# One maximum and one exponential over a pair of PSUM score banks in an attention kernel

## The chip, the cores and the metric

The kernel runs on one core of a Trainium2 chip. The metric is the device time of one execution in microseconds; lower is better. An execution is one launch over the whole input. The engines are TensorE (PE, and PEld for its weight loads), VectorE (DVE), ScalarE (ACT), GpSimd (POOL) and SyncE (SP); each runs its own list of instructions in order, and they wait for each other by semaphores.

## What is computed

The input `x` is 32 batches of 128 rows of 128 numbers. Two decoder layers run over it; each is self-attention, cross-attention against a context, and a mixture-of-experts block. The first layer's expert block holds a third attention of its own. Every attention has 16 heads of 8 numbers, so the score matrix of one head and batch is 128 x 128.

```python
x = x + _L0_attn_ref(_layernorm(x), ...)              # window mask of 64
x = x + _L0_xattn_ref(_layernorm(x), ctx, ctx, ...)   # no mask
x = x + _L0_ffn_ref(_layernorm(x), ...)               # causal attention inside, then 16 experts, top 2
x = x + _L1_attn_ref(_layernorm(x), ...)              # causal, rotary positions
x = x + _L1_xattn_ref(_layernorm(x), ctx, ctx, mask, ...)  # mask on keys
x = x + _L1_ffn_ref(_layernorm(x), ...)               # 8 experts, top 2
# in each attention, per batch and head:
attn = jax.nn.softmax(q @ k.T * scale + mask, axis=-1)
out = attn @ v
```

## The kernel before

Five attention layers (L0_attn, L0_xattn, L0_ffn's attention, L1_attn, L1_xattn) are run as a software pipeline over the 32 batches of each layer. The first three form one segment, the last two another; after each segment comes an expert phase. A turn `t` of the loop handles different batches at different steps: NORM (layer norm of batch `e`), PROJECT (transposition of the normed rows into `xT`, then K, V and Q of batch `a`), ROW_MAX (row-wise scores and their maxima of batch `c`), KEYS (key-wise scores and exponentials of batch `k`), FINISH (probabilities times V, division, output projection of batch `f`), and in L0_ffn and L1_xattn the router steps. Each engine's body lists its instructions for one turn in a fixed order, written by hand.

Scores are computed twice. The row-wise ones go to two PSUM banks, `rowmax_bank`, from which VectorE takes the negated maximum of each row and head. These maxima are transposed (L549), cast to `negmaxT` (L885), moved by a DMA into `shift_rows`, and added by a small matmul (the shift matmul) to the key-wise scores in the two banks of `score_bank`. ScalarE's exponential then writes the probabilities. A bank holds 512 numbers per partition, which is four heads. A batch has 16 heads, so four groups (`gr`), run as two pairs: each pair fills both banks. TensorE waits for both maxima or both exponentials of a pair before it fills the banks again:

```python
apart(pe, ..., (max_done, 4 * g + 2 * pair))     # row_scores
after(pe, exp_done, 4 * g + 2 * pair)            # key_scores
```

TensorE's turn in order: row scores of pair 0 (batch `c`), probabilities times V (`f`), transposition of the normed rows (`a`, L502), key scores of pair 0 (`k`), row scores of pair 1 (`c`), transposition of the PV result (L514), K, V and Q products (`a`), in router turns the transposition of the router's rows (L540), transposition of `att` (L543), key scores of pair 1 (`k`), transposition of the maxima (`c`, L549), output projection, router products.

The K product waits for `xT`, which ScalarE copies out of PSUM (L669, or L666 with a scale and a bias in L0_ffn). In the layers with cross-attention K and V are made from the context, but the wait stands before them all the same. The transposition of `att`, and that of the router's rows, wait for VectorE's `att` (L873), which follows the reciprocal `rden` (L870):

```python
after(pe, xT_done, ag + 1)
...
after(pe, att_done, fg + 1 if f is not None else B * (un + 1))
```

In each turn VectorE's `stats` and `r_stats` (layer norm statistics, the second for the router) are turned by L824 and L829 into `meanvar` and `r_meanvar`.

Of the kernel before, what the change touches and what calls it, by code (L numbers as in the profile page):

```python
# [26 lines left out]
F32 = mybir.dt.float32  # L27
# [58 lines left out]
def build(nc, x_in, ctx_in, keymask_in, weights_in, cols_in, out_bias_in, router_in, pack0_in, pack1_in,  # L86
# [5 lines left out]
    with ExitStack() as ctx:  # L92
# [55 lines left out]
        attT = sb("attT", [128, 2, S])  # L148
        bank = [ctx.enter_context(nc.psum_tensor(f"bank{i}", [128, 512], F32)) for i in range(8)]
        rowmax_bank, score_bank, o_bank, ot_bank, kv_bank, misc_bank = (  # L150
# [272 lines left out]
        def _(pe):  # L423
            def mm(dst, lhsT, rhs, first=True, last=True):
                return pe.matmul(dst, lhsT, rhs, start=first, stop=last)  # L425
# [10 lines left out]
            def row_scores(n, b, g, p, pair):  # L436

                st, groups = STAGES[n], (2 * pair, 2 * pair + 1)
                apart(pe, *([(negmaxT_done, g)] if pair == 0 else []),
                      *([(keyrow_done, b + 1)] if pair == 0 and st["mask"] == "keys" else []),  # L440
                      (max_done, 4 * g + 2 * pair))
                if st["mask"] is not None:
                    for gr in groups:
                        if st["mask"] == "keys":
                            mm(rowmax_bank[gr % 2][:], ones_bf[:, 0:128],
                               keyrow_bf[:, p, :].unsqueeze(1).to_broadcast([128, PER, S]), last=False)
                        else:
                            mm(rowmax_bank[gr % 2][:], ident_bf[:], masks[:, mask_of(st)[0], :], last=False)
                for gr in groups:
                    if pair == 0 and gr == 0:  # L450
                        after(pe, k_masked_done, g + 1)
                        after(pe, q_bf_done, g + 1)
                    mm(rowmax_bank[gr % 2][:], q_bf[GROUP_ROWS[gr], p, :], k_masked[GROUP_ROWS[gr], p],
                       first=st["mask"] is None).then_inc(rowmax_ps, 1)

            def key_scores(n, b, g, p, pair):
# [3 lines left out]
                if st["mask"] is not None:  # L460
                    for gr in groups:
                        if st["mask"] == "keys":
                            mm(score_bank[gr % 2][:], keyrow_bf[:, p, :], ones_bf[:], last=False)
                        else:
                            mm(score_bank[gr % 2][:], ident_bf[:], masks[:, mask_of(st)[1], :], last=False)
                if pair == 0:
                    after(pe, k_rows_done, g + 1)
                    after(pe, q_rows_done, g + 1)
                for gr in groups:
                    mm(score_bank[gr % 2][:], k_rows[GROUP_ROWS[gr], p, :], q_rows[GROUP_ROWS[gr], p],  # L470
                       first=st["mask"] is None, last=False)
                if pair == 0:
                    after(pe, shift_in[p], (b // 2 + (B // 2 * n + 1)) * 16)
                for gr in groups:
                    one = slice(32 * gr, 32 * gr + 1)
                    mm(score_bank[gr % 2][:], ones_bf[one, 0:128], shift_rows[one, p], first=False) \
                        .then_inc(score_ps, 1)
# [155 lines left out]
        def _(act):  # L633
            col = lambda i: cols[:, i:i + 1]

            def attention(segment):
                def exponential(kg, kp, gr):
                    after(act, score_ps, 4 * kg + gr + 1)
                    if gr == 0:
                        after(act, pv_ps, kg - 1)  # L640
                    act.activation(probs[:, kp, PER * gr:PER * gr + PER, :], score_bank[gr % 2][:],  # L641
                                   ACT.Exp, scale=SCALE).then_inc(exp_done, 1)

                def body(n_, t, par):
# [17 lines left out]
                    if a is not None:  # L662
# [7 lines left out]
                        ins.then_inc(xT_done, 1)  # L670
                    if k is not None:
                        exponential(kg, kp, 1)
                    if a is not None:
# [34 lines left out]
                    if k is not None:  # L708
                        exponential(kg, kp, 2)
                    if k is not None:  # L710
                        exponential(kg, kp, 3)
                    if a is not None and not rope_:
# [55 lines left out]
        def _(dve):  # L768
# [9 lines left out]
            def attention(segment):  # L778
                def body(n_, t, par):
# [9 lines left out]

                    def maximum(gr):  # L790
                        after(dve, rowmax_ps, 4 * cg + gr + 1)
                        if gr == 0:
                            after(dve, negmaxT_ps, cg - 1)
                        dve.tensor_reduce(negmax[:, cp, PER * gr:PER * gr + PER],  # L794
                                          rowmax_bank[gr % 2][:].rearrange("p (h k) -> p h k", k=S),
                                          X_AXIS, ALU.max, negate=True).then_inc(max_done, 1)
                    if c is not None:
# [14 lines left out]
                    if r is not None:  # L812
# [4 lines left out]
                        dve.bn_stats(r_stats[:, rp, :], rows_of[:, r, :]).then_inc(r_stats_done, 1)  # L817
                    if c is not None:
                        maximum(1)
                    if e is not None:  # L820
# [56 lines left out]
                    if c is not None:  # L877
                        maximum(2)
                        maximum(3)
                    if c is not None:  # L880
# [440 lines left out]
```

## Time and profile before

| | |
|---|---|
| median of 3 runs | 2004.54 us (2000.77 to 2011.44) |
| the profiled execution | 2002.93 us |
| its span, from first to last instruction | 2001.0 us |
| its mean granted TensorE clock | 0.939 of full |
| PE busy | 1670.2 us (83%) |
| DVE busy | 1062.3 us (53%) |
| ACT busy | 867.9 us (43%) |
| POOL busy | 746.5 us (37%) |

The span is what the trace covers; the time has 1.9 us more around it. Busy times are sums over stages with different limits, so a share says little about one stage. In the span L0_attn fills roughly 30 to 320 us, L0_xattn 320 to 551, L0_ffn's attention 551 to 840, the first expert phase follows, L1_attn fills 1060 to 1370, L1_xattn 1370 to 1690, and the second expert phase comes last.

### The profile page before, as it was taken

To read this page: it belongs to the slowest core of one execution; us is meant where nothing else is said; L and a number is where in the kernel's file an instruction comes from. 1 tells how busy PE (TensorE), PEld (TensorE's weight loads), DVE (VectorE), ACT (ScalarE), POOL (GpSimd) and SP (SyncE) were. 2 spreads that over 40 slices of the span, in tenths; PEclk is the share of its full clock that TensorE was granted. 3 is DMA by queue.
4 is the path that set the end of the run, shared out by engine and by line. 5 is a ranking of instruction groups with operands and counts; after the bars stand their busy time and mean duration, and the time that the engine had idled before them with its cause. 6 is when DMAs were issued, how large, how long until landed. Compare 5 with 4: busy or idle time off the path is not lost. (4 is left out here: it accounts for less than half of the span.)

```text
span 2001.0 us, 47696 instructions
## 1 busy us (share of the span) xinstructions
PE 1670.2 (83%) x13476; PEld 899.6 (45%) x13476; DVE 1062.3 (53%) x3440; ACT 867.9 (43%) x2062; POOL 746.5 (37%) x1254
## 2 busy tenths in 40 slices
PE   5999999888899999939978888889888888499920
PEld 2444444444444444417744444444444444277710
DVE  2455556666667777742235565655677776500023
ACT  1444445555555555434414444444444444244400
POOL 2222222333335665530034444442355555300056
PEclk7999999999999999969979898989999999699965
DMA  3000002323300000035610000000000000255522
GB/s 116 28 30 28 32 27 64 82 80 84 82 13 13 15 15 14 16 92 151 182 45 15 12 12 13 14 11 9 11 21 20 19 20 16 69 144 152 146 74 75
DMA packets 100444, 103.14 MB, mean 52 GB/s; under 512 B 13552, under 2 KB 78480, under 8 KB 100112
## 3 DMA queue, kind: packets, MB, share of 16 engines
q1 hardware_dynamic: 92176, 85.42, 14.9%
q0 software_dynamic: 8192, 16.79, 2.9%
q8 instruction: 38, 0.62, 0.1%
q14 instruction: 38, 0.31, 0.1%
HBM read 55.38 MB, written 46.14 MB: 51 GB/s over the span
## 5 line engine op out<-in xcount | busy, mean ns | idle before, releaser
L641 ACT ACTIVATE probs<-bank 128x512 f32<-128x512 f32 x640 | 365.3, 597 | 357.3 <-PE bank L425 357.3
L794 DVE TENSOR_REDUCE negmax<-bank 128x4 f32<-128x512 f32 x640 | 421.5, 679 | 36.2 <-PE bank L425 32.2
L425 PE MATMUL bank<-q_rows,k_rows 32*128 32x512 f32 x1280 | 367.6, 651 | 0.0
L1169 POOL DMA_INDIRECT moved<-expert_out,index x128 | 125.0, 976 | 465.6 <-DMA expert_out<-rows_out 329.0
L425 PE MATMUL bank<-masks,ident_bf 128*128 128x512 bf16 x768 | 237.5, 392 | 40.1 <-DVE negmaxT L885 35.9
L1202 POOL TENSOR_TENSOR k_masked<-kT,group_head 128x512 bf16<-128x512 f32 x160 | 166.5, 1040 | 193.7 <-ACT kT L688 188.8
L653 ACT ACTIVATE o_sb<-bank 128x512 f32<-128x512 f32 x160 | 95.5, 597 | 269.6 <-PE bank L425 269.6
L425 PE MATMUL bank<-probs,v_aug 128*9 128x128 f32 x5120 | 175.4, 279 | 5.9 <-ACT probs L641 1.5
L870 DVE RECIPROCAL rden<-bank 128x16 f32<-128x16 f32 x160 | 41.2, 257 | 247.8 <-PE bank L514 247.1
L745 ACT ACTIVATE hidden<-bank,pack 128x512 f32<-128x512 f32 x156 | 106.4, 687 | 148.4 <-PE bank L425 147.8
L425 PE MATMUL bank<-k_masked,q_bf 32*128 32x512 bf16 x640 | 127.9, 394 | 50.3 <-ACT q_bf L719 26.7
L1230 POOL DMA_INDIRECT expert_in<-sent,dest x128 | 132.2, 1033 | 73.6 <-POOL sent L1227 52.3
L885 DVE CAST negmaxT<-bank 16x128 bf16<-16x128 f32 x160 | 44.6, 279 | 213.8 <-PE bank L549 213.8
L1093 DVE TENSOR_TENSOR rows_out<-bank,pack 128x512 f32<-128x512 f32 x39 | 27.0, 692 | 238.0 <-PE bank L425 238.0
L425 PEld LDWEIGHTS bank<-q_rows,k_rows 32*128 32x128 f32 x1280 | 97.6, 186 | 121.4 <-issue 117.4
L425 PEld LDWEIGHTS bank<-probs,v_aug 128*9 128x9 f32 x5120 | 127.3, 92 | 46.4 <-issue 38.4
L425 PE MATMUL bank<-rowsT,pack 128*128 128x512 f32 x312 | 145.1, 609 | 3.6 <-issue 1.9
L425 PE MATMUL bank<-pack,hidden 128*128 128x128 f32 x1248 | 146.3, 276 | 0.0
L425 PEld LDWEIGHTS bank<-pack,hidden 128*128 128x128 f32 x1248 | 143.4, 193 | 1.0 <-issue 1.0
L425 PE MATMUL bank<-shift_rows,ones_bf 1*128 1x512 bf16 x640 | 124.1, 381 | 0.0
L425 PEld LDWEIGHTS bank<-masks,ident_bf 128*128 128x128 bf16 x768 | 68.5, 107 | 120.2 <-issue 117.0
L425 PE MATMUL bank<-xT,weights 128*128 128x128 f32 x640 | 118.6, 285 | 2.5 <-ACT xT L669 2.1
(167 smaller groups left out, 2540.1 us busy)
## 6 DMA issues: line engine op xcount, KB each, us to landing
expert_in<-hidden SPq DMA_DIRECT2D x32, 520.0 KB
tile_rows<-expert_in SPq DMA_DIRECT2D x55, 256.0 KB, 3.7
pack<-in_pack SPq DMA_DIRECT2D x39, 320.0 KB, 3.1
pack<-in_pack SPq DMA_DIRECT2D x39, 258.0 KB, 3.0
expert_out<-rows_out SPq DMA_DIRECT2D x39, 256.0 KB, 3.3
expert_in<-hidden SPq DMA_DIRECT2D x32, 256.0 KB
ctxT<-in_ctx SPq DMA_DIRECT2D x64, 64.0 KB
shift_rows<-negmaxT SPq DMA_DIRECT2D x160, 4.0 KB
```

Source lines behind the costliest of these rows:

```text
L425: return pe.matmul(dst, lhsT, rhs, start=first, stop=last)
L641: act.activation(probs[:, kp, PER * gr:PER * gr + PER, :], score_bank[gr % 2][:], ACT.Exp, scale=SCALE).then_inc(exp_done, 1)
L653: act.activation(o_sb[:, fp].rearrange("p j q -> p (j q)"), o_bank[:], ACT.Copy) \
L745: act.activation(hidden[:, p, f, 0:R], bank[f][:, 0:R], ACT.Gelu, bias=pack1[:, p, F + f:F + f + 1]).then_inc(gelu_done, 1)
L794: dve.tensor_reduce(negmax[:, cp, PER * gr:PER * gr + PER], rowmax_bank[gr % 2][:].rearrange("p (h k) -> p h k", k=S), X_AXIS, ALU.max, ne ...
L870: dve.reciprocal(rden[:, fp, :].unsqueeze(2), per_head[:, :, HD:HD + 1]).then_inc(rden_done, 1)
L885: dve.tensor_copy(negmaxT[:, cp, :], rowmax_bank[1][0:H, NEGMAX_COLS]).then_inc(negmaxT_done, 1)
L1093: dve.tensor_tensor(rows_out[:, p, 0:blocks, :], (o_bank, kv_bank)[p][:, 0:128 * blocks].rearrange("p (r d) -> p r d", d=D), pack2[:, p, F ...
L1169: pool.indirect_dma_start(out=moved[l][:, p, k, :], out_offset=None, in_=eout[l], in_offset=bass.IndirectOffsetOnAxis(ap=index[l][:, p, k: ...
L1202: pool.tensor_tensor(k_masked[:, ap], kT[:, ap, :].unsqueeze(1).to_broadcast([128, PER, S]), head_of_row, ALU.mult).then_inc(k_masked_done, 1)
L1230: pool.indirect_dma_start(out=xin[layer_of[wn]], out_offset=bass.IndirectOffsetOnAxis(ap=dest[:, wp, q:q + 1].bitcast(U32), axis=0), in_=s ...
```

## The change

The eight single PSUM tensors become two tensors of two banks, `row_pair` and `key_pair`, and four single banks. The row maxima of a pair of groups are taken by one VectorE instruction over both banks, and the exponentials of a pair by one ScalarE instruction over both. Each waits for the scores of both banks and raises its semaphore by 2, so the counts for which others wait stay as they are. The joint instruction of the first pair stands where the first of the two stood.

```diff
-        bank = [ctx.enter_context(nc.psum_tensor(f"bank{i}", [128, 512], F32)) for i in range(8)]
+        row_pair, key_pair = (ctx.enter_context(nc.psum_tensor(n, [128, 2, 512], F32)) for n in ("row_pair", "key_pair"))
+        single = [ctx.enter_context(nc.psum_tensor(f"bank{i}", [128, 512], F32)) for i in range(4, 8)]
+        bank = [pair[:, i, :] for pair in (row_pair, key_pair) for i in range(2)] + [x[:] for x in single]
...
-                def exponential(kg, kp, gr):
-                    after(act, score_ps, 4 * kg + gr + 1)
-                    if gr == 0:
+                def exponential(kg, kp, pair):
+                    after(act, score_ps, 4 * kg + 2 * pair + 2)
+                    if pair == 0:
                         after(act, pv_ps, kg - 1)
-                    act.activation(probs[:, kp, PER * gr:PER * gr + PER, :], score_bank[gr % 2][:],
-                                   ACT.Exp, scale=SCALE).then_inc(exp_done, 1)
+                    act.activation(probs[:, kp, HALF * pair:HALF * pair + HALF, :].rearrange("p h s -> p (h s)"),
+                                   key_pair[:].rearrange("p g c -> p (g c)"),
+                                   ACT.Exp, scale=SCALE).then_inc(exp_done, 2)
...
                         ins.then_inc(xT_done, 1)
-                    if k is not None:
-                        exponential(kg, kp, 1)
                     if a is not None:
                         rope_ = STAGES[an]["rope"]
...
                     if k is not None:
-                        exponential(kg, kp, 2)
-                    if k is not None:
-                        exponential(kg, kp, 3)
+                        exponential(kg, kp, 1)
...
-                    def maximum(gr):
-                        after(dve, rowmax_ps, 4 * cg + gr + 1)
-                        if gr == 0:
+                    def maximum(pair):
+                        after(dve, rowmax_ps, 4 * cg + 2 * pair + 2)
+                        if pair == 0:
                             after(dve, negmaxT_ps, cg - 1)
-                        dve.tensor_reduce(negmax[:, cp, PER * gr:PER * gr + PER],
-                                          rowmax_bank[gr % 2][:].rearrange("p (h k) -> p h k", k=S),
-                                          X_AXIS, ALU.max, negate=True).then_inc(max_done, 1)
+                        dve.tensor_reduce(negmax[:, cp, HALF * pair:HALF * pair + HALF],
+                                          row_pair[:].rearrange("p g (h k) -> p (g h) k", k=S),
+                                          X_AXIS, ALU.max, negate=True).then_inc(max_done, 2)
...
                         dve.bn_stats(r_stats[:, rp, :], rows_of[:, r, :]).then_inc(r_stats_done, 1)
-                    if c is not None:
-                        maximum(1)
...
                     if c is not None:
-                        maximum(2)
-                        maximum(3)
+                        maximum(1)
```

The lists of TensorE, GpSimd and SyncE keep their order. On ScalarE this is one turn of the first segment before the change; `bank` is any single PSUM bank, and the names in brackets are the semaphores waited for:

```order
L653 ACTIVATE o_sb<-bank 128x512 [waits oT_ps,pv_ps]
L657 ACTIVATE v_aug<-bank 128x16x8 [waits pv_ps]
L641 ACTIVATE probs<-bank 128x512 [waits pv_ps,score_ps]
L669 ACTIVATE xT<-bank 128x128 [waits kv_ps,xT_ps]
L641 ACTIVATE probs<-bank 128x512 [waits score_ps]
L688 ACTIVATE kT<-bank,cols 128x128 [waits k_masked_done,kv_ps]
L692 ACTIVATE q_bf<-bank,cols 128x128 [waits rowmax_ps,q_ps]
L697 ACTIVATE attT<-bank,cols 128x128 [waits y_ps,attT_ps]
L641 ACTIVATE probs<-bank 128x512 [waits score_ps] x2
L714 ACTIVATE k_rows<-bank,cols 128x128 [waits score_ps]
```

And the same turn of ScalarE in the changed kernel, whose line numbers are up to three higher or one lower:

```order
L656 ACTIVATE o_sb<-bank 128x512 [waits oT_ps,pv_ps]
L660 ACTIVATE v_aug<-bank 128x16x8 [waits pv_ps]
L643 ACTIVATE probs<-key_pair 128x1024 [waits pv_ps,score_ps]
L672 ACTIVATE xT<-bank 128x128 [waits kv_ps,xT_ps]
L689 ACTIVATE kT<-bank,cols 128x128 [waits k_masked_done,kv_ps]
L693 ACTIVATE q_bf<-bank,cols 128x128 [waits rowmax_ps,q_ps]
L698 ACTIVATE attT<-bank,cols 128x128 [waits y_ps,attT_ps]
L643 ACTIVATE probs<-key_pair 128x1024 [waits score_ps]
L713 ACTIVATE k_rows<-bank,cols 128x128 [waits score_ps]
```

The second group's exponential now stands, as part of the joint one, ahead of `xT` instead of behind it. On VectorE this is the part of a router turn of L0_ffn from the first maximum to `att`, before the change (BN_AGGR writes the mean and variance from the statistics):

```order
L794 TENSOR_REDUCE negmax<-bank 128x4
L811 BN_STATS stats<-x_all 128x6
L817 BN_STATS r_stats<-h_all 128x6
L794 TENSOR_REDUCE negmax<-bank 128x4
L824 BN_AGGR meanvar<-stats 128x2
L829 BN_AGGR r_meanvar<-r_stats 128x2
L834 TENSOR_TENSOR placed<-place,onehot 128x32
```

And there in the changed kernel:

```order
L793 TENSOR_REDUCE negmax<-row_pair 128x8
L810 BN_STATS stats<-x_all 128x6
L816 BN_STATS r_stats<-h_all 128x6
L821 BN_AGGR meanvar<-stats 128x2
L826 BN_AGGR r_meanvar<-r_stats 128x2
L831 TENSOR_TENSOR placed<-place,onehot 128x32
```

The second maximum no longer stands between the statistics and the instructions that read them.

## Rows read from the trace of the kernel before

**Rows 1.** The page's slices of the span: granted clock, in tenths.
```profile
PEclk7999999999999999969979898989999999699965
```

**Rows 2.** Groups by line, whole span: busy us, mean ns, idle before and releaser.
```profile
L641 ACT ACTIVATE probs<-bank 128x512 f32<-128x512 f32 x640 | 365.3, 597 | 357.3 <-PE bank L425 357.3
...
L678 ACT ACTIVATE raw<-bank 128x256 f32<-128x256 f32 x32 | 12.3, 384 | 37.6 <-PE bank L425 37.6
...
L794 DVE TENSOR_REDUCE negmax<-bank 128x4 f32<-128x512 f32 x640 | 421.5, 679 | 36.2 <-PE bank L425 32.2 <-issue 2.6
...
L870 DVE RECIPROCAL rden<-bank 128x16 f32<-128x16 f32 x160 | 41.2, 257 | 247.8 <-PE bank L514 247.1
...
L838 DVE TENSOR_REDUCE r_row<-placed 128x1 f32<-128x16 f32 x128 | 15.7, 164 | 2.2
```

**Rows 3.** Timeline of a turn of L0_xattn: start, length, instruction, idle before.
```profile
451.64 0.38 PE L425 MATMUL bank<-shift_rows,ones_bf 1*128 1x512 bf16 x2
...
452.05 0.60 ACT L641 ACTIVATE probs<-bank 128x512 f32<-128x512 f32 x1 [0.73 <-PE bank L425]
452.55 0.27 ACT L669 ACTIVATE xT<-bank 128x128 f32<-128x128 f32 x1
...
452.89 0.30 PEld L425 LDWEIGHTS bank<-ctxT,weights 128*128 128x128 f32 x2 [0.52 <-issue]
```

**Rows 4.** Groups by line in L0_xattn, 320 to 551 us.
```profile
L425 PEld LDWEIGHTS bank<-ctxT,weights 128*128 128x128 f32 x62 | 9.2, 188 | 17.0 <-issue 17.0
...
L543 PEld LDWEIGHTS bank<-ident,att 128*128 128x128 f32 x32 | 4.6, 144 | 0.0
```

**Rows 5.** Timeline of a turn of L0_attn.
```profile
206.37 0.27 ACT L669 ACTIVATE xT<-bank 128x128 f32<-128x128 f32 x1
...
206.94 0.30 PEld L425 LDWEIGHTS bank<-xT,weights 128*128 128x128 f32 x2
...
207.97 0.14 PEld L543 LDWEIGHTS bank<-ident,att 128*128 128x128 f32 x1 [0.28 <-DVE att L873]
```

**Rows 6.** Timeline of a turn of L0_ffn.
```profile
606.81 0.45 ACT L666 ACTIVATE xT<-bank,cols 128x128 f32<-128x128 f32 x1
...
607.46 0.30 PEld L425 LDWEIGHTS bank<-xT,weights 128*128 128x128 f32 x2
...
608.42 0.14 PEld L540 LDWEIGHTS bank<-ident,r_x 128*128 128x128 f32 x1 [0.21 <-issue]
```

**Rows 7.** Timeline of two turns of L1_attn.
```profile
1200.97 0.27 ACT L669 ACTIVATE xT<-bank 128x128 f32<-128x128 f32 x1
...
1201.57 0.53 PEld L425 LDWEIGHTS bank<-xT,weights 128*128 128x128 f32 x4
...
1211.03 0.27 ACT L669 ACTIVATE xT<-bank 128x128 f32<-128x128 f32 x1
...
1211.68 0.53 PEld L425 LDWEIGHTS bank<-xT,weights 128*128 128x128 f32 x4
```

**Rows 8.** Groups by line in L1_attn, 1060 to 1370 us.
```profile
L543 PEld LDWEIGHTS bank<-ident,att 128*128 128x128 f32 x29 | 4.2, 143 | 0.0
```

**Rows 9.** Timeline of a turn of L1_xattn.
```profile
1437.42 0.27 ACT L669 ACTIVATE xT<-bank 128x128 f32<-128x128 f32 x1
...
1438.07 0.30 PEld L425 LDWEIGHTS bank<-ctxT,weights 128*128 128x128 f32 x2
...
1439.03 0.14 PEld L540 LDWEIGHTS bank<-ident,r_x 128*128 128x128 f32 x1 [0.21 <-issue]
```

**Rows 10.** Timeline of VectorE in a turn of L0_ffn.
```profile
650.93 0.29 DVE L817 BATCH_NORM_STATS2 r_stats<-h_all 128x6 f32 x1
...
651.82 0.15 DVE L829 BATCH_NORM_AGGREGATE r_meanvar<-r_stats 128x2 f32<-128x6 f32 x1
...
653.17 0.09 DVE L855 MATCH_VALUE_LOAD topi<-r_row 128x8 f32 x1 [0.17 <-DVE r_row L852]
```

**Rows 11.** Timeline of L1_attn, the third `xT` after the first of rows 7.
```profile
1235.75 0.27 ACT L669 ACTIVATE xT<-bank 128x128 f32<-128x128 f32 x1
```

More of the change, by code:

```diff
@@ L444, in row_scores @@
                         if st["mask"] == "keys":
-                            mm(rowmax_bank[gr % 2][:], ones_bf[:, 0:128],
+                            mm(rowmax_bank[gr % 2], ones_bf[:, 0:128],
                                keyrow_bf[:, p, :].unsqueeze(1).to_broadcast([128, PER, S]), last=False)
                         else:
-                            mm(rowmax_bank[gr % 2][:], ident_bf[:], masks[:, mask_of(st)[0], :], last=False)
+                            mm(rowmax_bank[gr % 2], ident_bf[:], masks[:, mask_of(st)[0], :], last=False)
                 for gr in groups:
@@ L452, in row_scores @@
                         after(pe, q_bf_done, g + 1)
-                    mm(rowmax_bank[gr % 2][:], q_bf[GROUP_ROWS[gr], p, :], k_masked[GROUP_ROWS[gr], p],
+                    mm(rowmax_bank[gr % 2], q_bf[GROUP_ROWS[gr], p, :], k_masked[GROUP_ROWS[gr], p],
                        first=st["mask"] is None).then_inc(rowmax_ps, 1)
@@ L462, in key_scores @@
                         if st["mask"] == "keys":
-                            mm(score_bank[gr % 2][:], keyrow_bf[:, p, :], ones_bf[:], last=False)
+                            mm(score_bank[gr % 2], keyrow_bf[:, p, :], ones_bf[:], last=False)
                         else:
-                            mm(score_bank[gr % 2][:], ident_bf[:], masks[:, mask_of(st)[1], :], last=False)
+                            mm(score_bank[gr % 2], ident_bf[:], masks[:, mask_of(st)[1], :], last=False)
                 if pair == 0:
@@ L469, in key_scores @@
                 for gr in groups:
-                    mm(score_bank[gr % 2][:], k_rows[GROUP_ROWS[gr], p, :], q_rows[GROUP_ROWS[gr], p],
+                    mm(score_bank[gr % 2], k_rows[GROUP_ROWS[gr], p, :], q_rows[GROUP_ROWS[gr], p],
                        first=st["mask"] is None, last=False)
@@ L475, in key_scores @@
                     one = slice(32 * gr, 32 * gr + 1)
-                    mm(score_bank[gr % 2][:], ones_bf[one, 0:128], shift_rows[one, p], first=False) \
+                    mm(score_bank[gr % 2], ones_bf[one, 0:128], shift_rows[one, p], first=False) \
                         .then_inc(score_ps, 1)
```

## The prediction

> **What bounds the kernel now.** I began with the page's slices: TensorE's clock is granted at or near full nearly throughout the attention layers, with small dents in the second half [rows 1]. In each turn of these layers TensorE runs one fixed list in order; a wait in it delays all that follows, and the next turn too. So the question for an edit on VectorE or ScalarE is whether TensorE waits for what it moves.
>
> ScalarE's exponentials are the largest group on that engine, 640 of 597 ns, but the group was idle 357.3 us before them, released by TensorE: ScalarE has time to spare, it waits for scores. VectorE is idle 247.8 us before the reciprocals that lead to `att`, for TensorE too [rows 2]. That says nothing yet about what is queued behind an exponential. So I read the timeline of one turn in each layer, around the transposed activations `xT`, which stand between the first and the second exponential and which TensorE needs before its K, V and Q products.
>
> In L0_xattn [rows 3] the two shift matmuls that finish the score banks 0 and 1 are shown as one 0.38 us stretch, as long as one of them, so both banks are ready together. The exponential starts at 452.05, `xT` at 452.55 (0.10 before the exponential's end), and ends at 452.82. The K weight load comes at 452.89, 0.07 later, after 0.52 us of idling. So in this layer TensorE already waits for `xT`. Summed over the layer, that weight load has 17.0 us of idle before it, over 62 loads at two a turn, thus 31 turns of 0.55, and the attention transpose that follows has none [rows 4]: nothing behind K, V and Q would swallow a delay.
>
> **The change part by part.** *The exponential.* From 256 to 512 elements ScalarE's PSUM reads go from 384 to 597 ns (the one a copy, the other the exponential), 0.83 ns an element [rows 2]. Another 512 cost 0.426, so the joint one takes 1.02 us. The lower bound has no fixed part at all, 1024 x 0.83 = 0.85; the upper is two full ones, 1.19, should the bank boundary cost a fresh start. I take 1.02, as the slope comes from rows of the same engine and memory. `xT` now queues behind the whole of it. It starts at 1.02 - 0.10 = 0.92 after the exponential's start instead of 0.50: **0.42 us later** (0.25 to 0.59). Waiting for both banks adds nothing where they finish together. The second pair is harmless: its two exponentials ran back to back already, and the PV product that needs them comes after the row scores of the next turn.
>
> *What 0.42 costs in each layer.* TensorE is late by 0.42 less the gap it now leaves behind `xT` beyond 0.07.
> - L0_xattn: no gap [rows 3]. 31 turns x 0.42 = **13.0 us** (7.8 to 18.3).
> - L0_attn: `xT` ends at 206.64 and the load comes at 206.94, so it is late by 0.42 - 0.23 = 0.19. But the attention transpose behind it waits 0.28 for VectorE's `att` anyway [rows 5]. Cover 0.28 against 0.19: **0**. At the upper bound 0.36 - 0.28 = 0.08 in 32 turns, 2.6.
> - L0_ffn: `xT` takes 0.45 here and ends at 607.26; the load comes at 607.46, so it is late by 0.29. Behind it stands a wait of 0.21 before the router's transpose, for which the code also wants `att` [rows 6]. That covers all but 0.08; loads overlap their predecessors a little, so the true cover is somewhat larger. **About 0**, at most 0.08 x 32 = 2.6; at the upper bound of the exponential 0.25 x 32 = 8.
> - L1_attn: ends at 1201.24, load at 1201.57: late by 0.16. In the next turn 1211.30 and 1211.68: late by 0.11 [rows 7]. The attention transposes of this layer have 0.0 idle before them [rows 8], so nothing covers it. 0.135 x 27 turns (32 less those under a fallen clock, where TensorE is slower than `xT`) = **3.6 us**; 0 at the lower bound, 0.31 x 27 = 8 at the upper.
> - L1_xattn: ends at 1437.69, load at 1438.07, late by 0.11; 0.21 idle stands before the router's transpose [rows 9]. **0**; at the upper bound 0.28 - 0.21 in 32 turns, 2.2.
>
> *The maximum.* VectorE's reduction takes 679 ns for 512 elements and 164 for 16, 1.04 ns an element [rows 2], so the joint one takes 0.679 + 0.53 = 1.21 us. Where two stood one after the other that saves about 0.07 (they overlap by some 0.08, so 1.28 as a pair); bounds 1.07 without any fixed part and 1.36. In the first pair the second maximum moves ahead of the statistics. It is needed by TensorE's second row scores, later than either place. Its old place had a use, though: it lay between `r_stats` and `r_meanvar`. In a turn of L0_ffn `r_stats` ended at 651.22 and `r_meanvar` started at 651.82, with the maximum between. With a joint maximum of 1.21 in place of 0.68 ahead of it, `r_stats` ends near 651.75. VectorE's waits for its own results show at 0.17, so `r_meanvar` can start at 651.92, 0.10 later [rows 10]. Where VectorE's chain to `att` is what TensorE waits for, as late in L0_ffn, this costs 0 to 0.10 x 32 = 3.2; I take **2**. It does not add to the 0.29 above, as both meet in one wait. In the other layers I take nothing: most of the 247.8 us must lie in them [rows 2], where VectorE waits for TensorE ahead of `att`. The second pair saves 0.07 that nobody waits for, as the transpose of the maxima stands behind the score matmuls.
>
> The sum: 13.0 + 3.6 + 2 = 18.6 us on the profiled execution's 2002.93 (span 2001.0 and 1.9 around it) gives 2021.5. The median of the three runs is 1.6 above that execution, well inside their spread.
>
> The Trainium skill (Perfetto Trace Analysis, Optimizing Scalar/DVE Operations) says that where these engines aren't saturated but cause bubbles elsewhere, breaking instructions up may let work complete sooner. The change does the reverse on just such an engine; the idle of [rows 4] is such a bubble.
>
> **The rivals.**
> *The fixed costs count (faster).* Per turn the change removes two instructions on each of the two engines, 0.07 per pair on VectorE: 320 x 0.07 = 22 us if VectorE set the pace in every turn, 1981. It decides if over 140 of the 320 pairs lie on the path and `xT` is covered. Against it: 357 us of idle before the exponentials, and a saving that only the first pair of L0_ffn could hand on. 0.04. The Trainium skill's same section gives some 125 ns per VectorE and 51 ns per ScalarE instruction on PSUM, and says that grouping improves throughput if the engine is saturated. By those figures I estimate 56 us less busy time over both engines; the rows show neither engine saturated.
>
> *The delay is smaller.* The joint exponential comes near 0.85, or cover exists that one turn doesn't show. L0_xattn then pays 7.8 or less and L1_attn nothing: 2003 to 2011, which can't be told from no change. For it: ScalarE's price at 1024 is in no row. 0.18.
>
> *The clock falls in L0_xattn.* In L1_attn there are spells at a lower granted clock: two turns from 1211.03 to 1235.75 take 24.72 where a regular turn takes 10.06 (1200.97 to 1211.03) [rows 7, 11], so a spell costs 4.6. L0_xattn's slices, the seventh to the eleventh, show 9 throughout [rows 1]. The change adds 0.42 of idle to each of its turns, beside the 0.55 there. Two to four spells would give 2031 to 2040. Against it: the layer keeps its clock today with such an idle in every turn. 0.14. The Trainium skill (Perfetto Trace Analysis, Matmul Optimizations) says that this engine's power scales with utilization, which speaks for this rival.
>
> **How the numbers follow.** The forecast, 2021.5, has 0.64, with its own range of 2014 to 2031. Differences under 0.5%, 10 us, can't be told from none. Slower by more: 0.64 + 0.14 = 0.78; within: 0.18; faster: 0.04. The range takes in part of the smaller delay and most of the clock rival: 2008 to 2038.
>
> **What would show it.** Right: 320 exponentials of about 1.02 us; `xT` starting 0.92 after one; idle before the context weight load in L0_xattn near 30 us in place of 17.0, and turns there longer by 0.4; L0_attn's turns unchanged, with its wait for `att` shrunk from 0.28 to about 0.1. Wrong: an exponential far from 1.02; a first exponential that starts later after its shift matmuls than now; L0_xattn's turns longer by much less than `xT` is late; or a granted clock below full there.

## The result, and the profile after

The changed kernel took 2028.47 us in the median of three executions (2027.22 to 2102.6), the kernel before 2004.54. The ratio is 1.0125, with a 95% interval of 1.0066 to 1.0184: slower, inside the forecast's range of 2008 to 2038. The changed kernel's times scatter far more than those of the kernel before, because TensorE's granted clock falls in some of its executions for long stretches; the ratios leave out the executions that such stretches made longest, so a ratio can lie well under that of the two medians. The profile below is of a second profiled execution of the changed kernel, with a span of 2030.1 us; that of the kernel before was 2001.0.

The page's slices of the changed kernel, granted clock in tenths; the eighth, in L0_xattn, is now below 9:

```profile
PEclk7999999799999999978987999999999999699965
```

Its groups by line, for [rows 2]:

```profile
L793 DVE TENSOR_REDUCE negmax<-row_pair 128x8 f32<-128x1024 f32 x320 | 389.5, 1217 | 42.4 <-PE row_pair L427 27.3 <-issue 14.2
...
L643 ACT ACTIVATE probs<-key_pair 128x1024 f32<-128x1024 f32 x320 | 327.9, 1025 | 376.5 <-PE key_pair L427 260.8 <-issue 115.7
```

The joint instructions cost what was forecast, 1025 ns and 1217 ns for 1.02 and 1.21 us. ScalarE is busy 37 us less in its exponentials than in [rows 2] (327.9 for 365.3), VectorE 32 us less in its maxima. None of this reached the end. A turn of L0_xattn in the timeline, to be laid beside [rows 3]:

```profile
404.97 0.38 PE L427 MATMUL key_pair<-shift_rows,ones_bf 1*128 1x512 bf16 x2
...
405.46 1.02 ACT L643 ACTIVATE probs<-key_pair 128x1024 f32<-128x1024 f32 x1 [0.82 <-issue]
...
406.38 0.27 ACT L672 ACTIVATE xT<-bank 128x128 f32<-128x128 f32 x1
...
406.72 0.30 PEld L427 LDWEIGHTS bank<-ctxT,weights 128*128 128x128 f32 x2 [1.03 <-issue]
```

`xT` starts 0.92 after the exponential (0.50 before), and the K weight load stands idle 1.03 us instead of 0.52. The exponential itself also starts later after the shift matmuls, 0.49 for 0.41, which the forecast had at nothing. The groups of L0_xattn, 320 to 575 us, answer [rows 4]:

```profile
L427 PEld LDWEIGHTS bank<-ctxT,weights 128*128 128x128 f32 x60 | 9.1, 192 | 31.6 <-issue 31.6
...
L545 PEld LDWEIGHTS bank<-ident,att 128*128 128x128 f32 x32 | 4.8, 149 | 0.0
```

17.0 us of idle became 31.6, with nothing behind it to swallow the delay. In L0_attn the cover worked:

```profile
212.90 0.27 ACT L672 ACTIVATE xT<-bank 128x128 f32<-128x128 f32 x1
...
213.22 0.30 PEld L427 LDWEIGHTS bank<-xT,weights 128*128 128x128 f32 x2 [0.15 <-ACT xT L672]
...
213.98 0.14 PEld L545 LDWEIGHTS bank<-ident,att 128*128 128x128 f32 x1
```

The load now waits for `xT`, and the wait for `att` behind it (0.28 in [rows 5]) is gone: the turn is as long as before.

To set the layers side by side I cut each into turns, from one `xT` to the next, and took the granted clock of each turn. First the windows of 31 turns of L0_xattn, 30 of L0_ffn and 29 of L1_attn, before (window, length, busy time of PE, PEld, DVE, ACT, POOL, granted clock, DMA share, GB/s):

```profile
321.70:546.50 224.80, 194.04 (x1956) 107.64 (x1955) 143.02 (x372) 133.02 (x342) 70.73 (x124) 1.00 0.31 83
554.00:832.50 278.50, 261.82 (x2258) 129.28 (x2256) 206.26 (x799) 145.77 (x357) 156.41 (x295) 1.00 0.04 12
1051.50:1361.30 309.80, 271.08 (x2172) 134.72 (x2170) 176.96 (x486) 134.28 (x348) 143.28 (x200) 0.94 0.05 12
```

The same in the changed kernel, with four single turns of L0_xattn:

```profile
319.30:571.00 251.70, 205.86 (x1955) 112.83 (x1955) 143.42 (x311) 129.41 (x280) 70.90 (x124) 0.95 0.27 74
579.00:865.40 286.40, 264.48 (x2228) 129.75 (x2258) 209.03 (x741) 140.52 (x298) 157.99 (x297) 1.00 0.04 12
1086.50:1390.40 303.90, 262.89 (x2142) 130.77 (x2172) 175.38 (x428) 130.83 (x291) 143.02 (x199) 0.98 0.05 13
351.90:359.80 7.90, 6.23 (x63) 3.50 (x63) 4.73 (x11) 4.20 (x10) 2.29 (x4) 1.00 0.27 73
359.80:371.60 11.80, 10.95 (x63) 5.08 (x63) 4.33 (x9) 4.22 (x10) 2.29 (x4) 0.53 0.20 53
371.60:383.10 11.50, 10.10 (x64) 5.04 (x63) 5.02 (x12) 4.26 (x10) 2.29 (x4) 0.59 0.19 52
383.10:390.80 7.70, 6.23 (x63) 3.48 (x63) 4.54 (x11) 4.20 (x10) 2.29 (x4) 1.00 0.27 73
```

L0_xattn took 26.9 us more, L0_ffn 7.9 more, L1_attn 5.9 less. For about two turns (the second and third of the four, at 0.53 and 0.59) L0_xattn ran at or near 1.2 GHz, half the clock; before, its window shows 1.00. The profiled execution of the first comparison (2102.6 us) had it much worse:

```profile
318.20:615.40 297.20, 258.63 (x1955) 132.39 (x1955) 143.54 (x309) 130.09 (x280) 70.74 (x124) 0.74 0.23 63
```

So the time has two parts: turns that are longer at the full clock, and turns at a lower clock. The table has the mean of the turns with a granted clock of 1.00 and, in brackets, what the other turns of that layer took beyond that mean, in us, in one profiled execution of each kernel and in both of the changed one:

| kernel | L0_xattn | L0_ffn | L1_attn |
|---|---|---|---|
| before | 7.25 (0) | 9.28 (0) | 10.11 (16.7) |
| changed | 7.76 (11.2) | 9.55 (0) | 10.31 (4.9) |
| changed, the execution of 2102.6 us | 7.80 (55.3) | 9.58 (1.1) | 10.33 (25.0) |
| exponentials joined | 7.80 (67.7) | 9.40 (4.4) | 10.31 (6.9) |
| maxima joined | 7.24 (3.5) | 9.50 (0) | 10.14 (10.7) |
| order only | 7.73 (10.5) | 9.35 (0) | 10.29 (3.0) |
| wait for both banks | 7.28 (1.7) | 9.28 (0) | 10.11 (16.8) |
| xT first, single | 6.98 (14.0) | 9.27 (0) | 10.12 (19.4) |
| xT first, joint | 6.99 (18.0) | 9.49 (0) | 10.12 (12.8) |
| changed, filled | 7.76 (0) | 9.58 (0) | 10.38 (17.7) |
| changed, router statistics first | 7.77 (18.8) | 9.52 (0) | 10.33 (25.0) |
| xT first, single, L0_xattn filled | 7.00 (0) | 9.29 (0) | 10.13 (15.1) |
| the same, L1_attn filled too | 7.00 (0) | 9.29 (0) | 10.11 (1.7) |
| the same, both joins | 7.00 (0) | 9.50 (0) | 10.13 (0) |

At the full clock L0_attn is 8.93 to 8.95 in every row and L1_xattn 9.95 to 10.02; at a lower clock L1_xattn lost 2.8 us before, 4.2 in the changed kernel and up to 12 in others.

### The profile page after: what moved, and what is told of

It reads as the page before. It is cut to its first block and busy times, and to the rows that moved or that the text cites. A ratio compares the mean times of both kernels' runs of the same rounds, so it can differ in the third digit from the quotient of the medians.

```text
span 2100.2 us, 46895 instructions
## 1 busy us (share of the span) xinstructions
PE 1752.9 (83%) x13345; PEld 934.3 (44%) x13476; DVE 1067.3 (51%) x3120; ACT 843.9 (40%) x1742; POOL 747.8 (36%) x1254
## 5 line engine op out<-in xcount | busy, mean ns | idle before, releaser
L643 ACT ACTIVATE probs<-key_pair 128x1024 f32<-128x1024 f32 x320 | 327.9, 1025 | 414.5 <-PE key_pair L427 285.2
L793 DVE TENSOR_REDUCE negmax<-row_pair 128x8 f32<-128x1024 f32 x320 | 389.8, 1218 | 43.1 <-PE row_pair L427 27.4
L427 PE MATMUL key_pair<-q_rows,k_rows 32*128 32x512 f32 x1280 | 395.8, 697 | 0.0
L881 DVE CAST negmaxT<-row_pair 16x128 bf16<-16x128 f32 x160 | 44.6, 279 | 275.0 <-PE row_pair L551 275.0
L427 PE MATMUL row_pair<-k_masked,q_bf 32*128 32x512 bf16 x640 | 133.9, 413 | 48.8 <-ACT q_bf L718 25.8
L427 PEld LDWEIGHTS key_pair<-q_rows,k_rows 32*128 32x128 f32 x1280 | 103.7, 198 | 127.4 <-issue 125.3
L427 PE MATMUL row_pair<-masks,ident_bf 128*128 128x512 bf16 x380 | 118.6, 393 | 39.4 <-DVE negmaxT L881 36.0
L427 PE MATMUL key_pair<-shift_rows,ones_bf 1*128 1x512 bf16 x640 | 131.3, 404 | 0.0
L516 PE MATMUL bank<-ident,o_sb 128*128 128x128 f32 x640 | 113.3, 303 | 1.4 <-ACT o_sb L656 1.4
L427 PEld LDWEIGHTS bank<-xT,weights 128*128 128x128 f32 x640 | 102.0, 211 | 27.3 <-ACT xT L669 11.9
```

Of the source, the lines that this page charges most:

```text
L516: ins = pe.transpose(ot_bank[:, 128 * j:128 * j + 128], o_sb[:, fp, j, :], ident[:])
L643: act.activation(probs[:, kp, HALF * pair:HALF * pair + HALF, :].rearrange("p h s -> p (h s)"), key_pair[:].rearrange("p g c -> p (g c)"), ...
L793: dve.tensor_reduce(negmax[:, cp, HALF * pair:HALF * pair + HALF], row_pair[:].rearrange("p g (h k) -> p (g h) k", k=S), X_AXIS, ALU.max, ...
L881: dve.tensor_copy(negmaxT[:, cp, :], rowmax_bank[1][0:H, NEGMAX_COLS]).then_inc(negmaxT_done, 1)
```

## The experiments

**The changed kernel again**, to have its scatter and another profile.

> The changed kernel itself, for a closer ratio and a profile at an undisturbed clock. Theory A (the copy of xT is queued behind the joint exponential, and TensorE waits for xT): 2022 to 2032, with L0_xattn's turns 0.4 to 0.5 us longer than before, L1_attn's 0.13 to 0.23, L0_attn's and L1_xattn's the same. Rival C (the clock falls in L0_xattn): the granted clock is below full in L0_xattn, and turns of 11 us and more stand among those of 7.2 to 8.

Seven executions: 2031.98 to 2112.84, median 2065.95, ratio 1.031 (1.025 to 1.037). The mean granted clock follows the time: 0.938 at 2031.98, 0.917 at 2065.95, 0.888 at 2112.84. The kernel before, beside it, had 1998.11 to 2027.46 in 17 executions. The comparison's first median is thus near the fast end of what this kernel does.

**One half alone.** The maxima stay apart and only the exponentials are joined (lines against the changed kernel):

```diff
+                    if c is not None:
+                        maximum(1)
...
-                        maximum(1)
+                        maximum(2)
+                        maximum(3)
```

> Only the exponentials are joined; the four maxima stay single. Theory A: nearly the whole loss is here, +18 to +24 us. Rival M (the maxima, by the waits that the moved maximum had covered on VectorE, make most of the loss): under +8 us.

Six executions from 2018.81 to 2111.95, median 2092.51, ratio 1.012 (1.003 to 1.020): by time the forecast of 18 to 24 us is neither met nor refuted. The turns decide: all of L0_xattn's loss is here (7.80), and the fallen clock too (67.7 us in the profiled execution). The other half, joint maxima with single exponentials:

> Only the maxima are joined; the four exponentials stay single. Theory A: 0 to +6 us, all of it in the late turns of L0_ffn, where VectorE sets when att is ready. Rival M: +15 us or more. Rival F (fixed costs of instructions count): -5 us or less.

2009.83, ratio 1.001 (0.997 to 1.005). L0_xattn and L1_attn are as before; only L0_ffn is longer, 9.50 for 9.28, about 6.5 us, too little to show in the whole.

**The order without the joining.** Four single exponentials, the second moved ahead of `xT` (lines against the kernel before):

```diff
                         exponential(kg, kp, 0)
+                        exponential(kg, kp, 1)
...
                         ins.then_inc(xT_done, 1)
-                    if k is not None:
-                        exponential(kg, kp, 1)
```

> Nothing is joined; the second exponential of the first pair is only moved ahead of xT on ScalarE. Theory A (place in the queue, not size): xT is 0.485 us later, so L0_xattn 31 x 0.485 = 15 and L1_attn 27 x 0.2 = 5, in all +15 to +24 us. Rival J (joining itself costs: the access across two banks, or the wait for both): under +5 us, and xT no later than in the kernel before.

2033.77, ratio 1.013 (1.006 to 1.019), and turns of 7.73 in L0_xattn and 10.29 in L1_attn. Here too `xT` comes late, 0.97 after the start of the first exponential, and TensorE stands idle for it:

```profile
405.86 1.09 ACT L643 ACTIVATE probs<-key_pair 128x512 f32<-128x512 f32 x2 [0.74 <-PE key_pair L427]
406.83 0.28 ACT L672 ACTIVATE xT<-bank 128x128 f32<-128x128 f32 x1
407.19 0.30 PEld L427 LDWEIGHTS bank<-ctxT,weights 128*128 128x128 f32 x2 [1.08 <-issue]
```

A kernel in which nothing is joined loses the same time in the same layers: the place of `xT` costs, not the longer instruction. The Trainium skill (Perfetto Trace Analysis, Optimizing Scalar/DVE Operations) says that breaking instructions up may let work complete sooner where an unsaturated engine causes bubbles elsewhere. This run narrows that: with the exponentials broken up, but in the joined order, L0_xattn's turns are 7.73 us for the joined 7.76.

**The wait for both banks alone.** The kernel before, whose first exponential of a pair waits for both. Like the other variants it declares its PSUM banks as the changed kernel does, so that the two-bank tensors by themselves are tested here too:

```diff
-                    after(act, score_ps, 4 * kg + gr + 1)
+                    after(act, score_ps, 4 * kg + 2 * (gr // 2) + 2)
```

> The kernel before, four exponentials and four maxima a turn, but the first exponential of each pair now waits until the scores of both banks are there. Theory: beyond its length, joining delays xT by the time between the two banks' last matmuls, 0.08 to 0.09 us, so xT moves from 0.41 + 0.50 to 0.50 + 0.50 us behind the first bank's shift matmul, L0_xattn turns grow from 7.21 to 7.29 us and L1_attn turns from 10.18 to 10.26 us: 31 x 0.08 + 27 x 0.08, about +5 us, ratio 1.002. Rival, as the prediction had it: the two banks finish together as far as ScalarE is concerned, 0.00 a turn, ratio 1.000. In either case the granted clock of L0_xattn stays as before.

2007.66, ratio 1.002 (0.9995 to 1.005). Averaged over the turns at the full clock of L0_xattn, the first exponential starts 0.45 us after the shift matmuls before, 0.48 here and 0.53 in the changed kernel. The wait for the second bank therefore costs 0.03, not the 0.08 expected and not the 0.00 of the prediction; it shows in L0_xattn (7.28) and not in L1_attn. The other 0.05 comes with the joint instruction, by what way stays open.

**xT first.** `xT` ahead of all exponentials, first with nothing joined:

```diff
-                    if k is not None:
-                        exponential(kg, kp, 0)
                     if a is not None:
                         after(act, xT_ps, ag + 1)
...
                         ins.then_inc(xT_done, 1)
+                    if k is not None:
+                        exponential(kg, kp, 0)
```

> Nothing is joined; on ScalarE the copy to xT stands ahead of all four exponentials. Theory: in L0_xattn TensorE's weight load of ctxT waits for xT and for nothing else (0.52 us idle a turn before), so it starts behind the transposes of o_sb: turns fall from 7.21 to about 6.7 us, 31 x 0.52 = -16 us, around 1989 us, ratio 0.992, and the idle before the ctxT weight load falls from 17.0 us to near zero. Rival: the wait moves on (to k_masked or to the maxima, which then come last), and the time is the same within 0.3%; the turns of L0_xattn show which.

2013.73, ratio 1.007 (1.004 to 1.009): slower, which neither theory had. The wait did go, with 0.0 idle before the K weight load of L0_xattn, but only half of it was won, because the transposition of `att` waits next:

```profile
L427 PEld LDWEIGHTS bank<-ctxT,weights 128*128 128x128 f32 x60 | 9.8, 205 | 0.0
...
L545 PEld LDWEIGHTS bank<-ident,att 128*128 128x128 f32 x32 | 4.7, 147 | 7.7 <-DVE att L875 7.7
```

Turns at the full clock are 6.98, so 31 x 0.27 = 8.4 us are gained, and 14.0 are lost at a lower clock. The windows are a turn at the full clock, the turn in which it fell (0.86) and the next, at half of it:

```profile
393.00:399.90 6.90, 6.16 (x66) 3.40 (x63) 4.52 (x12) 4.28 (x13) 2.29 (x4) 1.00 0.30 83
428.00:435.80 7.80, 6.96 (x67) 4.08 (x65) 4.69 (x13) 4.33 (x13) 2.58 (x6) 0.86 0.37 95
435.80:447.20 11.40, 10.93 (x67) 5.36 (x65) 4.64 (x12) 4.36 (x13) 2.55 (x5) 0.50 0.21 58
```

Then with both joins:

> The changed kernel, both joins, with xT moved ahead of the joint exponential on ScalarE. Theory (the place of xT, not the joining, costs the time): the turns of L0_xattn fall to those of the kernel with single exponentials and xT first, no stretch of it runs at the low clock, the times lie within 0.5% of each other, and what stays of the loss is L0_ffn's 0.2 to 0.3 us a turn on VectorE (+6 to +9 us): 1994 to 1999 us, ratio 0.995 to 0.998. Rival (joining costs by itself, whatever the order): over 2015 us, ratio above 1.005.

2013.24, ratio 1.002 (0.999 to 1.005). Turns of 6.99 show again that the joining costs nothing there once `xT` is ahead of it, but the times lie between 1996 and 2033: the clock fell here too (18.0 us), which the theory had ruled out.

**Filled waits.** The changed kernel with three extra matmuls a turn in L0_xattn, ahead of the wait for `xT`; their output is overwritten:

```diff
-                        after(pe, xT_done, ag + 1)
                         after(pe, k_done, ag)
                         after(pe, v_done, ag)
+                        if an == 1:
+                            for _ in range(3):
+                                mm(kv_bank[:], ident_bf[:], ones_bf[:])
+                        after(pe, xT_done, ag + 1)
```

> The changed kernel with three extra 512-column matmuls a turn of L0_xattn, written to the bank that K and V are about to fill, queued just ahead of TensorE's wait for xT; they compute nothing that is used. Theory: the long times of the changed kernel come from TensorE's clock falling in L0_xattn, and it falls because TensorE is idle there for about 0.9 us a turn; with about 0.65 us of that filled the clock of L0_xattn stays at 2.4 GHz, turns stay at 7.7 us, and all times lie near 2020 to 2026 us, ratio 1.008 to 1.011, with a scatter like that of the kernel before (under 1%). Rival (the clock falls for another reason, for all that TensorE does in the turn): times scatter up to 2060 and beyond as in the changed kernel, and the profile shows the low clock in L0_xattn; the extra matmuls then make its turns longer still.

2038.93, five executions within 2032.98 to 2045.43. Most of the scatter is gone, and L0_xattn keeps the full clock with turns as long as the changed kernel's:

```profile
321.40:561.80 240.40, 213.21 (x2017) 116.28 (x2045) 143.37 (x311) 129.17 (x280) 70.77 (x124) 1.00 0.29 77
```

The repeat of the changed kernel had scattered on another chip; on this one the unfilled kernels with `xT` first, above, did lose their clock in L0_xattn. The median missed the forecast of 2020 to 2026 by 13 us: L1_attn, which is not filled, lost 17.7 us at a lower clock in the profiled execution, and its full turns are 10.38 for 10.31, perhaps from the new order of waits, which stands there too; that is not shown.

**Statistics ahead of the maximum.** In turns with router steps the joint first maximum stands behind `stats` and `r_stats`:

```diff
-                    if c is not None:
+                    if c is not None and r is None:
                         maximum(0)
...
                         dve.bn_stats(r_stats[:, rp, :], rows_of[:, r, :]).then_inc(r_stats_done, 1)
+                        if c is not None:
+                            maximum(0)
```

> The changed kernel with one move on VectorE: in the turns that have a second normalisation (L0_ffn and L1_xattn) the joint first maximum stands behind the two statistics instead of ahead of them, so that it covers VectorE's wait for its own result as a maximum did before. Theory: the loss of L0_ffn is that uncovered wait; its turns at the full clock fall from 9.55 us to the 9.35 us that they have with the exponentials late and the maxima apart, about -6 us of the whole; L0_xattn stays at 7.76 us a turn at the full clock, so the kernel stays behind the kernel before, ratio 1.005 to 1.012. Rival (the second maximum's later place costs, not the uncovered wait): L0_ffn stays at 9.55 us.

2061.25, ratio 1.019 (1.013 to 1.026), where 1.005 to 1.012 was forecast; L0_ffn has 9.52, hardly less than 9.55, as the rival had it. Its late turns come in two kinds, and the move helped one and hurt the other. Measured from one `att` to the next, they took 9.30 and 9.70 before, 9.45 and 10.14 in the changed kernel, 9.29 and 10.23 here. With the maxima alone joined they take 9.45 and 10.16, so the loss of these turns is the maxima's. In the first kind the uncovered wait was the whole loss (9.29 again). In the second, VectorE stands idle ahead of `stats`, for what the profile does not show; before, the maximum had stood in between (VectorE's timeline):

```profile
742.73 0.18 DVE L952 TENSOR_TENSOR carry<-bank,carry 128x32 f32<-128x32 f32 x1
743.41 0.29 DVE L810 BATCH_NORM_STATS2 stats<-x_all 128x6 f32 x1 [0.51 <-issue]
...
744.12 1.22 DVE L793 TENSOR_REDUCE negmax<-row_pair 128x8 f32<-128x1024 f32 x1
```

**The way to a faster kernel.** Nothing joined, `xT` first, and three extra matmuls at the end of L0_xattn's turns, in the wait ahead of the `k_masked` scores:

```diff
                         mm(o_bank[:, 0:D], attT[:, fp, :], weights[:, 4 * fn + 3, :]).then_inc(y_ps, 1)
+                        if fn == 1:
+                            for _ in range(3):
+                                mm(ot_bank[:], ident_bf[:], ones_bf[:])
```

> Nothing joined, xT ahead of the exponentials, and three extra 512-column matmuls at the end of each turn of L0_xattn, in TensorE's wait of 0.64 us ahead of the k_masked scores (written to the bank of att's transposes, computing nothing that is used). Theory: with xT first and no extra work L0_xattn had turns of 6.98 us at the full clock, but lost 14 us again to a stretch at the low clock; if idle time of TensorE lets the clock fall there, the filled turns stay at 2.4 GHz, L0_xattn takes about 31 x 7.0 = 217 us instead of 224.8, and the time is 1993 to 1999 us, ratio 0.995 to 0.998. Rival (the clock falls there whatever fills the wait): the same 2005 to 2024 us as without the extra matmuls.

1993.75, ratio 0.994 (0.992 to 0.996), as the theory had it. Then L1_attn as well:

```diff
+                if pair == 0 and n == 3:
+                    for _ in range(3):
+                        mm(rowmax_bank[0], ident_bf[:], ones_bf[:])
                 if st["mask"] is not None:
```

> As the kernel with xT first and the filled turns of L0_xattn, with three more extra matmuls a turn in L1_attn, ahead of the mask matmuls, where TensorE next waits 0.85 us for q_bf. Theory: L1_attn's stretches at the low clock, which cost 17 to 19 us in the kernel before and in the one with xT first, go as well: L1_attn at 29 x 10.1 = 294 us instead of 310 to 313, the whole at 1975 to 1985 us, ratio 0.986 to 0.991. Rival (those stretches have another cause): L1_attn keeps turns of 12 us and more at granted clocks of 0.7 to 0.9, and the time is that of the kernel filled in L0_xattn alone.

1975.49, ratio 0.985 (0.983 to 0.988). L0_xattn and L1_attn:

```profile
315.70:532.60 216.90, 210.78 (x2015) 115.26 (x2046) 143.21 (x374) 132.85 (x342) 70.78 (x124) 1.00 0.32 85
1035.80:1330.70 294.90, 272.83 (x2230) 136.86 (x2259) 178.97 (x493) 135.71 (x349) 144.74 (x201) 0.99 0.05 13
```

Against the kernel before, 224.8 and 309.8: 7.9 us from the earlier `xT`, 14.9 from the clock of L1_attn. Most of what else the profiled execution gained lies in the first two turns of each segment, 4.1 us shorter in both, and about as much in the other kernels with `xT` first. Last, the same with both joins:

> Both joins, as in the changed kernel, with xT ahead of the joint exponential and the extra matmuls in L0_xattn and L1_attn: place and clock are those of the fastest kernel so far, and only the joining differs from it. Theory: joining costs by itself only VectorE's 0.2 us a turn in L0_ffn (9.49 against 9.29 us, 32 turns, +6.5 us) and gives nothing back in the other layers, whose turns end on waits that the joined instructions do not shorten: 1979 to 1985 us, ratio 0.987 to 0.991, L0_xattn 7.0 and L1_attn 10.1 us a turn without stretches at the low clock. Rival: with the place repaired, the 0.06 us that each joined instruction saves shows at last, and the time is below 1973 us, ratio under 0.984.

1978.64, ratio 0.986 (0.981 to 0.991), just under the forecast, well above the rival's 1973, and not to be told by time from the kernel without joins. Between the two profiled executions two layers differ clearly. L1_xattn took 9 us more, nearly all of it in turns at a lower clock. L0_ffn took 285.1 for 278.6 us over 30 turns at the full clock (the first window with joins, the second without):

```profile
541.70:826.80 285.10, 262.42 (x2264) 129.60 (x2261) 207.41 (x730) 142.34 (x298) 155.75 (x296) 1.00 0.04 13
```
```profile
539.90:818.50 278.60, 260.75 (x2233) 129.64 (x2262) 204.87 (x790) 146.06 (x358) 155.97 (x296) 1.00 0.04 13
```

So even with the place and L0_xattn's and L1_attn's clock repaired no layer shows a gain from the joins, and in L0_ffn they cost 6.5 us.

## Why the prediction was right, and which terms were off

- *Mechanism and sign held.* `xT` behind the joint exponential is the cause, shown by the order-only kernel and by `xT` first. L0_attn and L1_xattn paid nothing, as forecast.
- *L0_xattn: 13.0 forecast, 31 x 0.51 = 15.8 measured at the full clock.* Of the 0.51, 0.43 is `xT` behind the exponential's start (0.42 forecast). The failed step is "waiting for both banks adds nothing": the exponential starts 0.08 later, 0.03 of it from that wait.
- *L1_attn: 3.6 forecast, 27 x 0.20 = 5.4.* The same 0.08 was missing.
- *L0_ffn: 2 forecast, 7.9 measured.* Joining the maxima alone costs 0.22 a turn, 6.5 us, and `xT` behind two exponentials 0.07 (order only) to 0.12 (joined), put at about 0; as forecast the two do not add up in full. For the maxima the mechanism was right and undersized. The step that failed is the 0.10 between `r_stats` and `r_meanvar`, taken as the only wait left open. A turn of the second kind in the changed kernel:

```profile
735.24 0.17 DVE L950 TENSOR_TENSOR carry<-bank,carry 128x32 f32<-128x32 f32 x1
735.77 1.23 DVE L793 TENSOR_REDUCE negmax<-row_pair 128x8 f32<-128x1024 f32 x1 [0.36 <-issue]
736.91 0.28 DVE L810 BATCH_NORM_STATS2 stats<-x_all 128x6 f32 x1
737.11 0.28 DVE L816 BATCH_NORM_STATS2 r_stats<-h_all 128x6 f32 x1
737.38 0.18 DVE L821 BATCH_NORM_AGGREGATE meanvar<-stats 128x2 f32<-128x6 f32 x1
737.70 0.18 DVE L826 BATCH_NORM_AGGREGATE r_meanvar<-r_stats 128x2 f32<-128x6 f32 x1
737.92 0.19 DVE L831 TENSOR_TENSOR placed<-place,onehot 128x32 f32<-128x32 f32 x1
```

The same turn before:

```profile
706.60 0.17 DVE L954 TENSOR_TENSOR carry<-bank,carry 128x32 f32<-128x32 f32 x1
707.06 0.69 DVE L794 TENSOR_REDUCE negmax<-bank 128x4 f32<-128x512 f32 x1 [0.29 <-issue]
...
708.71 0.17 DVE L824 BATCH_NORM_AGGREGATE meanvar<-stats 128x2 f32<-128x6 f32 x1
708.80 0.15 DVE L829 BATCH_NORM_AGGREGATE r_meanvar<-r_stats 128x2 f32<-128x6 f32 x1
708.88 0.19 DVE L834 TENSOR_TENSOR placed<-place,onehot 128x32 f32<-128x32 f32 x1
```

From `carry` to `placed` it is 2.68 for 2.28: the maximum starts 0.07 later, `r_meanvar` comes 0.32 instead of 0.09 after `meanvar`, and `placed` 0.22 instead of 0.08 after that. The distance grew in three places, not one.
- *The sum.* At the full clock the terms make 15.8 + 7.9 + 5.4 = 29 us for the 18.6 forecast. The median came out at 24 more; in the profiled execution the low clock added 11.2 in L0_xattn and took 11.8 less in L1_attn (4.9 for 16.7), while in that of 2102.6 us it added 55.3 and 8.3. So the size of the whole came right in part by luck: the terms were 10 us too small, the clock decides where a time comes out, and of the eleven executions of the changed kernel on record four lie in the range; the median of the repeat, 2065.95, does not.
- *The clock rival, given 0.14, came true beside the forecast* in the profiled executions of the changed kernel, and in most of its repeats to a size (up to 2113 us) that its two to four spells did not reach. Its price of 4.6 a spell was too small: two turns near 1.2 GHz cost 11.8 + 11.5 - 2 x 7.76 = 7.8 us in L0_xattn, and a spell can go on for a dozen turns. That these falls make the scatter is borne out by the filled kernel, where the falls in L0_xattn and most of the scatter are gone together (12 us from end to end, for 81 in the repeat).

## What to carry to other kernels

Before two instructions are joined, look at what stands between them in the engine's queue and who waits for it: here a join saved 0.10 to 0.12 us of busy time (32.0 and 37.4 us over 320), which nobody waited for, and the instruction that slipped behind one cost 0.5 us a turn. An instruction that a busier engine waits for belongs ahead of one that has time, and independent work between two dependent instructions of one engine is worth its place, as VectorE's second maximum was between the statistics and their readers. Where a turn is long in one execution and not in another, read the granted clock of single turns before anything else; TensorE's waits can be filled with matmuls whose output is overwritten, and that was worth more here (14.9 us in L1_attn) than the best place of `xT`, which gave 7.9 only with L0_xattn filled as well.

## What was not expected of the hardware

- A fall of TensorE's clock was followed by a dozen turns near 1.2 GHz in the 2102.6 us execution (55 us lost in L0_xattn), and by two in another of the same program.
- How idle TensorE is in a turn does not by itself say whether its clock falls. Turns of the kernel with `xT` first were busy 6.16 of 6.90 us at the full clock and fell; turns of the kernel before, 194.04 of 224.80, did not in its profile. Extra matmuls ended the falls in both layers where they were put (210.78 of 216.90 busy). What in the turn decides stays open. The Trainium skill (Perfetto Trace Analysis, Matmul Optimizations) says that this engine scales its power with utilization and should get its matmuls back to back; the filled kernels agree, the pair just named shows that there is more to it.
- A joint exponential over two banks starts 0.05 us later after its scores than a single one that waits for the same two (0.53 and 0.48 us after the shift matmuls in L0_xattn).
